# FP4 feed-forward: the first scale group of the up product kept as raw FP4 values and scaled after the matmul

### Which function is being tuned?

```python
w_gu = _dequant_fp4(gate_up_packed, gate_up_scales, 128)   # value * scale
w_down = _dequant_fp4(down_packed, down_scales, 128)
gate_up = jnp.einsum('bsh,oh->bso', x, w_gu)               # 512 -> 2 * 1408
gate, up = gate_up[..., :I], gate_up[..., I:]
h = jax.nn.silu(gate) * up
y = jnp.einsum('bsi,hi->bsh', h, w_down)
return y / jnp.sqrt(jnp.mean(y * y, axis=-1, keepdims=True) + EPS)
```

### What was edited?

For the up product, scale group 0 of every block takes two passes of raw values into a ring bank. ScalarE copies that bank times the scale into a new buffer `up_sum`, VectorE adds `pU` (groups 1 to 3, three passes each) to it, and the product reads `up_sum`. A block now uses the ring five times instead of four. In block 10 the ring use of the up group comes after the four uses of the transposes of the next group's input. The decode leaves the 128 columns of that group out of the scaled values and of the low part, and several semaphores of loads and decode steps are merged.

```diff
-    USES = FB * DB + GT
+    BLOCK_USES = DB + 1
+    TURN_USE = FB * BLOCK_USES - 1
+    USES = TURN_USE + GT + 2
...
+    def up_use(b):
+        return b * BLOCK_USES + DB if b < FB - 1 else TURN_USE + GT
...
             j = value_index(i)
             wait_slot(dve, scales_loaded[j % 2], j, j, 2)
             wait_item(dve, wlo_ready, j, back=2)
             wait_item(dve, e5_ready, b)
-            dve.scalar_tensor_tensor(out=value[:, j % 2], in0=words[:, b % 2].bitcast(F8E5)[:, c * CH:(c + 1) * CH],
-                                     scalar=EXP5_UP, in1=scales[:, j % 2], op0=ALU.mult,
+            raw = P if c == 1 else 0
+            dve.scalar_tensor_tensor(out=value[:, j % 2, raw:], in0=words[:, b % 2].bitcast(F8E5)[:, c * CH + raw:(c + 1) * CH],
+                                     scalar=EXP5_UP, in1=scales[:, j % 2, raw:], op0=ALU.mult,
                                      op1=ALU.mult).then_inc(value_ready, 1)
...
         def product(n, slot, b):
             h = parity(slot, b)
             wait_item(dve, silu_ready, n, per=FB, of=b)
+            wait_item(dve, up_ready, n, per=FB, of=b)
+            dve.tensor_tensor(H[:, h], H[:, h], up_sum[:], ALU.mult).then_inc(h_ready, 1)
+
+        def up_add(n, slot, b):
+            wait_item(dve, up_scaled_ready, n, per=FB, of=b)
             wait_item(dve, gu_ready, n, per=FB, of=b)
-            dve.tensor_tensor(H[:, h], H[:, h], pU[:], ALU.mult).then_inc(h_ready, 1)
+            dve.tensor_tensor(up_sum[:], up_sum[:], pU[:], ALU.add).then_inc(up_ready, 1)
...
             for b in range(FB):
+                stages.append(last_block(up_add, b))
                 stages.append(last_block(product, b))
...
+        def up_scaled(n, slot, b):
+            wait_item(act, up_group_ready, n, per=FB, of=b)
+            if b:
+                wait_item(act, h_ready, n, per=FB, of=b - 1)
+            else:
+                wait_item(act, h_ready, n, back=1, per=FB)
+            at = FB * DB + b
+            act.activation(up_sum[:], ring(up_use(b))[:], ACT.Copy, scale=gate_s[:, at:at + 1]).then_inc(up_scaled_ready, 1)
...
+            wait_item(pe, gate_ready, n, per=FB * (DB - 1), of=b * (DB - 1))
+            if b == FB - 1 and not (isinstance(n, int) and n == NG - 1):
+                wait_item(pe, x_hi, n, back=-1, per=GT, of=1)
+                wait_item(pe, x_lo, n, back=-1, per=GT, of=1)
+            elif b == FB - 1:
+                wait_item(pe, gate_ready, n, per=FB * (DB - 1), of=b * (DB - 1) + 1)
+            for part in (0, 1):
+                mm = pe.matmul(ring(up_use(b))[:], gate_w(0, 0, b, 1), XT[part][slot][:, 0], start=part == 0, stop=part == 1)
+            mm.then_inc(up_group_ready, 1)
             if b:
-                wait_item(pe, h_ready, n, per=FB, of=b - 1)
+                wait_item(pe, up_ready, n, per=FB, of=b - 1)
             else:
-                wait_item(pe, h_ready, n, back=1, per=FB)
-            for g in range(DB):
+                wait_item(pe, up_ready, n, back=1, per=FB)
+            for g in range(1, DB):
                 mm = split_matmul(pe, pU[:], [gate_w(s, g, b, 1) for s in (0, 1)],
-                                  [x[slot][:, g] for x in XT], g == 0, g == DB - 1)
+                                  [x[slot][:, g] for x in XT], g == 1, g == DB - 1)
             mm.then_inc(gu_ready, 1)
```

More of the change, by code:

```diff
@@ L1285, in fp4_ffn @@
     gamma, beta = overlay["gamma_bc"], overlay["beta_bc"]
+    up_sum = overlay["up_sum"]
     gate_s, gate_s16 = overlay["gate_scales"], overlay["gate_scales_f16"]
@@ L1293, in fp4_ffn @@
     pR, pU, pY = place["pR"], place["pU"], place["pY"]
-    shift_loaded = m.sem("shift_loaded")
     words_loaded, scales_loaded = m.sems("words_loaded", 2), m.sems("scales_loaded", 2)
-    gate_s_loaded, gate_s_ready = m.sem("gate_s_loaded"), m.sem("gate_s_ready")
+    gate_s_ready = m.sem("gate_s_ready")
     gate_w_ready = m.sem("gate_w_ready")
     group_ready, first_ready, gate_ready = m.sem("gate_group_ready"), m.sem("first_group_scaled"), m.sem("gate_summed")
-    nibble_ready, mid_ready, e5_ready, value_ready = (m.sem(n) for n in ("nibble_ready", "mid_ready", "e5_ready", "value_ready"))
+    code_order, e5_ready, value_ready = (m.sem(n) for n in ("code_order", "e5_ready", "value_ready"))
     whi_ready, wlo_ready = m.sem("w3_hi_ready"), m.sem("w3_lo_ready")
@@ L1308, in fp4_ffn @@
     x_turned, x_hi, x_lo = m.sem("x3_turned"), m.sem("x3_hi"), m.sem("x3_lo")
+    up_group_ready, up_scaled_ready, up_ready = m.sem("up_group_ready"), m.sem("up_group_scaled"), m.sem("up_summed")
     gu_ready, silu_ready, h_ready = m.sem("gu3_ready"), m.sem("silu3_ready"), m.sem("h3_ready")
@@ L1340, in x_bank @@
     def x_bank(n, t):
-        return pR[2] if isinstance(n, int) and n == 0 else ring(USES - GT + t)
+        return pR[2] if isinstance(n, int) and n == 0 else ring(TURN_USE + t)
     DECODE, MIX, TURN = 117, 122, 127
@@ L1415, in early @@
                 load_words(0)
-                sp.dma_start(shift[:], io["nibble_shift"]).then_inc(shift_loaded, 16)
+                sp.dma_start(shift[:], io["nibble_shift"]).then_inc(consts_loaded, 16)
                 load_scales(1)
                 load_scales(2)
-                sp.dma_start(gate_s16[:], io["fp4_gate_scales"]).then_inc(gate_s_loaded, 16)
+                sp.dma_start(gate_s16[:], io["fp4_gate_scales"]).then_inc(consts_loaded, 16)
                 load_words(1)
@@ L1458, in codes @@
             if b == 0:
-                dve.wait_ge(shift_loaded, 16)
+                dve.wait_ge(consts_loaded, 64)
             wait_slot(dve, words_loaded[b % 2], b, b, 2)
             dve.tensor_scalar(w, w, shift[:, 0:1], signed(0xF0F0F0F0), ALU.logical_shift_left,
-                              ALU.bitwise_and).then_inc(nibble_ready, 1)
-            wait_item(dve, nibble_ready, b)
+                              ALU.bitwise_and).then_inc(code_order, 1)
+            dve.wait_ge(code_order, 2 * b + 1)
             wait_item(dve, e5_ready, b, back=1)
             dve.tensor_scalar(mid[:], w, 3, 0x0E0E0E0E, ALU.logical_shift_right,
-                              ALU.bitwise_and).then_inc(mid_ready, 1)
-            wait_item(dve, mid_ready, b)
+                              ALU.bitwise_and).then_inc(code_order, 1)
+            dve.wait_ge(code_order, 2 * b + 2)
             dve.scalar_tensor_tensor(out=w, in0=w, scalar=signed(0x80808080), in1=mid[:],
@@ L1475, in weights @@
                 if b == 0:
-                    dve.wait_ge(gate_s_loaded, 16)
+                    dve.wait_ge(consts_loaded, 64)
                     dve.tensor_copy(gate_s[:], gate_s16[:]).then_inc(gate_s_ready, 1)
@@ L1520, in mix_3 @@
             if isinstance(n, int) and n == 0:
-                dve.wait_ge(consts_loaded, 32)
+                dve.wait_ge(consts_loaded, 64)
                 dve.tensor_scalar(gamma[:], gamma[:], gates[:, 1:2], None, ALU.mult).then_inc(affine_ready, 1)
@@ L1567, in gate_group @@
             wait_item(dve, group_ready, n, per=FB * DB, of=b * DB + g)
-            dve.scalar_tensor_tensor(out=H[:, h], in0=ring(b * DB + g)[:], scalar=gate_s[:, b * DB + g:b * DB + g + 1],
+            dve.scalar_tensor_tensor(out=H[:, h], in0=ring(b * BLOCK_USES + g)[:], scalar=gate_s[:, b * DB + g:b * DB + g + 1],
                                      in1=H[:, h], op0=ALU.mult, op1=ALU.add).then_inc(gate_ready, 1)
@@ L1664, in w_lo @@
             wait_item(pool, whi_ready, j)
-            pool.tensor_tensor(w_lo_all[:, j * CH:(j + 1) * CH], value[:, j % 2], chunk_hi(i).bitcast(F32),
+            raw = P if i % BCH == 1 else 0
+            pool.tensor_tensor(w_lo_all[:, j * CH:(j + 1) * CH][:, raw:], value[:, j % 2, raw:], chunk_hi(i)[:, raw:].bitcast(F32),
                                ALU.subtract).then_inc(wlo_ready, 1)
@@ L1698, in first_scaled @@
             two_blocks_ago(act, h_lo, n, b)
-            act.activation(H[:, parity(slot, b)], ring(b * DB)[:], ACT.Copy,
+            act.activation(H[:, parity(slot, b)], ring(b * BLOCK_USES)[:], ACT.Copy,
                            scale=gate_s[:, b * DB:b * DB + 1]).then_inc(first_ready, 1)
+        def up_scaled(n, slot, b):
[6 more added lines that the diff above has]
+            act.activation(up_sum[:], ring(up_use(b))[:], ACT.Copy, scale=gate_s[:, at:at + 1]).then_inc(up_scaled_ready, 1)
         def silu(n, slot, b):
@@ L1736, in w_hi @@
                 wait_item(act, e5_ready, b)
-                act.activation(chunk_hi(i), words[:, b % 2].bitcast(F8E5)[:, 0:CH], ACT.Copy,
+                w, at = block_hi(b)
+                act.activation(w[:, at:at + CH + P], words[:, b % 2].bitcast(F8E5)[:, 0:CH + P], ACT.Copy,
                                scale=EXP5_UP).then_inc(gate_w_ready, 1)
@@ L1741, in w_hi @@
             wait_item(act, value_ready, j)
-            act.activation(chunk_hi(i), value[:, j % 2], ACT.Copy).then_inc(whi_ready, 1)
+            raw = P if i % BCH == 1 else 0
```

(23 more changed lines are left out.)

### Where does the old version spend its time?

One profiled execution on the slowest core, in us unless ns is written; L12 is line 12 of the kernel. 1 busy time (PEld: TensorE's weight loads), 2 busy tenths in 40 slices (PEclk: granted clock), 3 DMA queues, 4 the chain that ended last, 5 costly groups with the idle time before them and its releaser, 6 DMA issues.

```text
span 2183.6 us, 27274 instructions
## 1 busy us (share of the span) xinstructions
PE 2066.7 (95%) x9270; PEld 1666.1 (76%) x9270; DVE 1563.5 (72%) x2891; ACT 709.7 (33%) x1247; POOL 750.4 (34%) x807
## 2 busy tenths in 40 slices
PE   3898879999999999999999999977999999999997
PEld 2676658888888888888888888765788888888886
DVE  5888768878888887665555445896876876877854
ACT  4767623333333333221112112223333233233232
POOL 5777635555545554332222222442210110110100
PEclk9999999999999999999999999988999999999999
DMA  3445321222222222233211113523010010010100
GB/s 138 151 164 174 126 78 64 82 84 82 83 78 82 83 83 78 92 123 119 82 58 59 58 59 112 174 88 106 10 49 28 22 49 20 30 48 0 39 20 20
DMA packets 96838, 168.76 MB, mean 77 GB/s; under 512 B 9268, under 2 KB 21684, under 8 KB 96709
## 3 DMA queue, kind: packets, MB, share of 16 engines
q1 hardware_dynamic: 96708, 167.14, 21.8%
HBM read 112.54 MB, written 54.56 MB: 77 GB/s over the span
## 4 chain that ended last, share of the span: by engine, by line
PE 79%; DVE 6%; DMA 1%; ACT 1%; issue 1%; SPq 0%; POOL 0%; DVEq 0%; POOLq 0%; ACTq 0%
PE pUp L113 28%; PE pY L113 20%; PE pGate L113 15%; PE pGate L1781 5%; PE pHT L113 3%; PE pHT L952 2%; PE pXT L1781 2%; PE pXT L952 1%; PE pOut L113 1%; DVE ln_stats L1491 0%; DVE x_quantised L1189 0%; DVE z_group L1515 0%; PE pXT L1833 0%; DMA xT_lo<-x_quantisedT_lo 0%; DVE fp_values L1483 0%
## 5 line engine op out<-in xcount | busy, mean ns | idle before, releaser
L847 POOL TENSOR_TENSOR h_quantised<-h_quantised,h_rounders 128x512 f32<-128x512 f32 x128 | 149.4, 1167 | 561.5 <-DVE h_quantised L841 561.5
L1159 DVE TENSOR_TENSOR pUp<-h_quantised,pUp 128x512 f32<-128x512 f32 x128 | 88.6, 692 | 261.9 <-ACT h_quantised L1044 261.9
L113 PE MATMUL pY<-mx_w_hi,hT_hi 128*128 128x512 f32 x512 | 215.2, 420 | 3.8 <-DVE x_quantised L1189 3.8
L113 PE MATMUL pGate<-mx_w_hi,xT_hi 128*128 128x512 f32 x512 | 208.2, 407 | 4.7 <-DVE x_quantised L841 2.9
L113 PE MATMUL pY<-mx_w_hi,hT_lo 128*128 128x512 f32 x512 | 204.1, 399 | 0.0
L113 PE MATMUL pY<-mx_w_lo,hT_hi 128*128 128x512 f32 x512 | 203.6, 398 | 0.0
L113 PE MATMUL pGate<-mx_w_hi,xT_lo 128*128 128x512 f32 x512 | 203.3, 397 | 0.0
L113 PE MATMUL pGate<-mx_w_lo,xT_hi 128*128 128x512 f32 x512 | 202.9, 396 | 0.0
L113 PE MATMUL pUp<-mx_w_hi,xT_hi 128*128 128x512 f32 x512 | 202.2, 395 | 0.0
L113 PE MATMUL pUp<-mx_w_lo,xT_hi 128*128 128x512 f32 x512 | 202.2, 395 | 0.0
L113 PE MATMUL pUp<-mx_w_hi,xT_lo 128*128 128x512 f32 x512 | 201.9, 394 | 0.0
(11 more groups left out here) (243 smaller groups left out, 5144.8 us busy)
## 6 DMA issues: line engine op xcount, KB each, us to landing
w_tiles<-in_w_tiles SPq DMA_DIRECT2D x48, 256.0 KB, 3.0
xT_hi<-x_quantisedT_hi SPq DMA_DIRECT2D x48, 256.0 KB, 2.8
xT_lo<-x_quantisedT_lo SPq DMA_DIRECT2D x48, 256.0 KB, 3.3
x_quantised<-x_after_half_ffn SPq DMA_DIRECT2D x48, 256.0 KB, 2.4
x_tiles<-in_x SPq DMA_DIRECT2D x16, 512.0 KB, 3.8
ctx_tiles<-in_ctx SPq DMA_DIRECT2D x16, 512.0 KB, 6.0
ctx_transposed<-in_ctxT SPq DMA_DIRECT2D x16, 512.0 KB, 4.8
x_after_attention<-x_tiles SPq DMA_DIRECT2D x16, 512.0 KB, 3.0
```

Of the source, the lines that this page charges most:

```text
L113: mm = pe.matmul(out, stationary[a], moving[b], start=first and n == 0, stop=last and n == 2)
L847: pool.tensor_tensor(V_, V_, A_, ALU.subtract).then_inc(sub, 1)
L1159: dve.tensor_tensor(values, V[:, u % 2], values, ALU.mult).then_inc(h_ready, 1)
```

### How fast was the old version?

| what | value |
|---|---|
| median of 3 runs | 2184.78 us (2183.04 to 2192.62) |
| profiled execution, its own time | 2185.4 us |
| its span in the trace | 2183.6 us |
| TensorE busy | 2066.7 us (95%) |
| VectorE busy | 1563.5 us (72%) |
| ScalarE busy | 709.7 us (33%) |
| GpSimd busy | 750.4 us (34%) |

### What did the forecast say?

The prediction took TensorE to bound the kernel where the change acts. Its terms, -19.8 + 3.5 (first group) + 5.6 (blocks 1 and 2) + 0.5 (tail) = -10.2 us, gave 2174.6 us, range 2166 to 2182.5.

### Did it help?

Change in run time: +0.83%.

The changed kernel is slower: 2204.23 us (median of 4 runs, 2201.41 to 2209.17) against 2185.53 us for the kernel before, a ratio of 1.0083 with a 95% interval of 1.0061 to 1.0106. The forecast was 10 us faster; it came out about 19 us slower. The profiled execution took 2201.41 us, the least of the four; its span in the trace is 2199.6 us.

What follows compares the result with a forecast made beforehand.

Steps and rivals of the forecast that it cites:

- TensorE sets the pace, a pass costs 0.225 us, 88 passes are 19.8 us: Where the change acts: TensorE is the bound, and removing one of 12 up passes per block saves 19.8 us.
- The added VectorE work is one addition of about 0.69 us per block; the product keeps its price: Every block: one ScalarE scaling and one VectorE addition right before the product, about 0.69 us each, estimated from the product.
- In most blocks the added VectorE work fits: Most 7.1 us blocks: VectorE rises to about 88% busy, its 0.61 us wait before a product taking most of the addition.
- The first group loses its gain, 3.5 us given back: First token group, also decoding weights: VectorE is nearly full, some five blocks lose their gain, about +3.5 us in all.
- Block 1 loses 0.45 us to the ring bank and block 2 0.35 us: Blocks 1 and 2: raw pass awaits a ring bank, then VectorE is late; 0.8 us in seven groups, 5.6 us.
- The tail is longer by 0.5 us: End of the kernel: the tail grows by one VectorE addition, 0.5 us.
- The strongest way to be slower: VectorE lags behind in every layer-norm block: Layer-norm blocks: additions delay VectorE, lag reaches ring banks; 0.35 us per block gives about 2196 us; slower by over 0.5%: 0.06.

### Why was the prediction wrong?

The main cause of the outcome: the change moved the product's second input from the PSUM bank `pU` to the SBUF buffer `up_sum`. In each of the first seven groups GpSimd adds beta to a 128x2048 tile for 4.6 us at the very time of one product, and that product, its inputs both in SBUF now, took 4.5 us instead of 0.69. The matmul pass that waited behind it started 2.4 us late in a steady group, and the group became 3.4 us dearer than with GpSimd's addition cut to one column. Writing the sum into `pU` and reading the product from there, with the same operations on every engine, brought the product back to 0.69 us and the kernel from 1.0083 to 0.9972 of the time before, some 24 us by these ratios. The Trainium skill, in "SBUF — State Buffer", section "Who interferes with whom", says that a VectorE instruction with two SBUF inputs contends with a GpSimd instruction that reads SBUF, while one with at most one SBUF input, outside the two-port performance modes, does not, and that the issue order decides which of the two blocks. The traces agree: GpSimd had started at 1798.82 us, the product came at 1799.45 and ended 0.55 us after GpSimd.

Point by point:

- *TensorE sets the pace, a pass costs 0.225 us, 88 passes are 19.8 us.* It held. 88 matmuls are missing in the trace, and TensorE's normal spacing stayed 0.23 us.
- *The added VectorE work is one addition of about 0.69 us per block; the product keeps its price.* This is the step that failed. The addition did take 0.69 us. But the sum had no term for the product, whose price was read with one input in PSUM, while the change gives it both in SBUF, and no term for GpSimd. The old price is right for 81 products and wrong for seven, at 4.4 to 4.5 us; behind these seven the kernel lost about 27 us.
- *In most blocks the added VectorE work fits.* It held. With GpSimd's addition cut to one column and VectorE's operations unchanged, a group took 82.13 us against 83.50 before the change, 1.4 us less; the forecast for a steady group was 2.5 - 0.8 = 1.7 us less. With the sum in PSUM and the whole GpSimd addition it was 0.8 us less.
- *The first group loses its gain, 3.5 us given back.* With 2.5 us saved this made the group 1.0 us longer. It became 5.8 us longer, counted from the first gate pass to the first transpose (93.6 us against 87.8), so 8.3 us were given back. With the GpSimd operation cut it was 87.2 us (1.9 us given back), with the sum in PSUM 90.0 us (4.7 us given back), so 3.5 us lies between the two and the excess is the blocked product's: 3.6 to 6.4 us. It is dearer there because VectorE is already behind with decoding and TensorE waits 6.9 us. The spread is mostly the clock: behind the gap eleven passes start 0.43 us or more apart, at a granted clock of 0.50; the kernel with the sum in PSUM has such a stretch too, behind a gap of 3.55 us, and the one with GpSimd's operation cut has none behind 3.54 us.
- *Block 1 loses 0.45 us to the ring bank and block 2 0.35 us.* The sum came out near, the mechanism differs in part. In block 1 of a steady group TensorE first waits for ScalarE: gate group 3 started 0.66 us after the pass before it, for a first scaling that was late because ScalarE's new scaling of the up group now stands ahead of the four squares. The raw pass behind it started 0.53 us after its predecessor. Together 0.7 us over the normal spacing. In block 2 of the group TensorE lost nothing: no two passes started more than 0.3 us apart.
- *The tail is longer by 0.5 us.* It held. From the last up pass to the end are 18.3 us against 17.7 before. The last stretch as a whole, from the transposes on, became 1.2 us shorter, which is what 2.5 - 0.8 - 0.5 gives.
- *The strongest way to be slower: VectorE lags behind in every layer-norm block.* The direction was right and the reason was not. The kernel with the sum in PSUM has the same VectorE operations in each block as the changed one and was about 24 us faster. The traces show VectorE's lateness in one part of the loss: GpSimd starts its addition when VectorE has written its input, and in the changed kernel that addition ended 1.4 us after the start of the last down pass on average, where in the kernel before it ended 0.2 us after it. The blocked product held TensorE up that much longer.

Put together: with the GpSimd operation out of the way the changed kernel's span is 2172.5 us, 11.1 us under the 2183.6 of before, and the forecast sum was -10.2 us; by the ratio of all its runs (0.9955) it was 9.8 us. That the sum came so near is in part luck, since the first group gave back less than forecast and the steady groups gained less. The blocked products add 27.1 us (2199.6 - 2172.5): 6.4 in the first group and 3.4 in each of six more, and the few tenths left are spread over the rest. In each of the six, 2.4 us are the longer gap, and most of the remaining 1.0 us is the lower clock behind three of the gaps. The kernel before, with GpSimd's operation cut in the same way, took 1.0006 of its time, so this is a cost that the change created and not one that it found.

### What carries over to other kernels?

When an operand of a VectorE operation moves from PSUM to SBUF, look at what GpSimd does at that time: price the operation with the operand's new place, beside every GpSimd operation that can overlap it, and not from a row of the same shape with another place. Adding in place in the PSUM bank kept the product clear of GpSimd here, and the addition took 0.69 us as it did with its output in SBUF. The blocked operations of these traces are counted as busy and not as idle, so they do not show in the waits of VectorE, and hardly in the mean of their group (1.0 us, worked out from 81 products of 0.69 and seven of 4.5); look at the longest record of a group, and at what the operations behind it release. When a block is found, look also at where its end falls against the engine that sets the pace: a product blocked for about as long, read from a copy of `pU` in the kernel before, cost 0.6 us per group where GpSimd was done as the last down pass started, and in the changed kernel 3.4 us, where GpSimd was done 1.4 us later and one more operation stood in between.

### What did the runs show that was not expected?

The record of a blocked operation holds the whole block: it begins while GpSimd is at work, right behind the VectorE operation before it, and ends 0.55 us after GpSimd is done, once in each of the first seven groups, in all four traces with the whole addition of beta (the kernel before, the changed one, the sum in PSUM, the product from a copy). In the changed kernel the 88 products of line L1582, minimum, median and maximum in ns:

```profile
L1582 DVE TENSOR_TENSOR h<-h,up_sum x88: 691/693/4529, 1505.3 to 2182.6; 128x512 f32<-128x512 f32 x88
```

The gap on TensorE can cost more than its length. In the third group the passes behind it started 0.43 us apart for six steps, at a granted clock of 0.50, the lower of the two levels (1.2 GHz), and only then 0.23 us apart again. The timeline, and a line of busy time by stretch with the clock behind the five engines:

```profile
1715.92 0.39 PE L113 MATMUL pY<-fp_w_hi,xT_lo 128*128 128x512 f32 x1
1718.47 0.79 PE L1826 MATMUL pXT<-x3T_hi,fp_w_hi 128*128 128x512 f32 x1 [2.16 <-DVE h L1575]
...
1719.91 0.63 PE L113 MATMUL pUp<-x3T_lo,fp_w_hi 128*128 128x512 f32 x1
1720.34 0.63 PE L113 MATMUL pUp<-x3T_hi,fp_w_lo 128*128 128x512 f32 x1
...
1721.94 0.40 PE L113 MATMUL pUp<-x3T_hi,fp_w_hi 128*128 128x512 f32 x1
...
1719.20:1721.40 2.20, 2.20 (x7) 1.71 (x6) 2.20 (x4) 0.91 (x2) 0.00 (x0) 0.50 0.00 0
```

Six steps of 0.43 instead of 0.23 us are 1.2 us more. Of the six groups behind the first, three had such a stretch, behind gaps of 2.43, 2.55 and 2.96 us, and three had none, behind gaps of 2.61, 2.66 and 2.82 us, so the gap's length alone does not decide it in these traces.
